# The shared keys of all chunks as one unit on column tiles, repeated by transfers through DRAM

## The diff under test

Eight units become five: the queries of chunks 0 and 1, the keys of all four chunks, and the queries of chunks 2 and 3. The key unit projects each shared key once, on 32 columns of the array, chunk c on column tile c, so that its 128 rows are (chunk, d, g). It has a rope table of its own, loaded into `aux`. In AG it is split into high and low part (on VectorE, behind the last unit), both parts are stored to DRAM, and every load into `four` reads the keys from there, each row repeated for four heads. In AL it is stored to DRAM, GpSimd clears `kz` after the last scores of AG, and four transfers write the rows of each group. The masks by group are gone, and so are the dense key weights. The values are computed one chunk per unit instead of one in two.

```diff
+        UNITS = (0, 1, None, 2, 3)
+        KEYS = UNITS.index(None)
+        def rotated(m):
+            return rope_t[:, (m + 3) % 4]
 SyncE
+            def store_own_keys(to, src, done):
+                sp.dma_start(to.rearrange("d g (c s) -> c (d g) s", c=NC), src).then_inc(done, 16)
+            def load_group_keys():
+                sp.wait_ge(q["kn"], WAS[AL]["kn"] + 1)
+                store_own_keys(scr_l, own_keys, s_lk)
+                sp.wait_ge(s_clear, 1)
+                sp.wait_ge(s_lk, 16)
+                for g in range(NG):
+                    sp.dma_start(kz[g:P:NG, g], scr_l[:, g].unsqueeze(0).broadcast_to([G, D, T])).then_inc(s_kz[g], 16)
 load_four
-                for part, high, low, side in (("k", k_high, k_low, 1), ("q", q_high, q_low, 0)):
+                if a == AG and k == 0:
+                    for i, kind in enumerate(("kh", "kl")):
+                        sp.wait_ge(q[kind], was[kind] + 1)
+                        store_own_keys(scr_g[i], k_high[:, i * CH:(i + 1) * CH].bitcast(F32), s_gk[i])
+                parts = (("q", q_high, q_low, 0),) if a == AG else (("k", k_high, k_low, 1), ("q", q_high, q_low, 0))
...
+                if a == AG:
+                    for i in range(4):
+                        if k == 0 and i < 2:
+                            sp.wait_ge(s_gk[i], 16)
+                        sp.dma_start(four[i:P:4, k % 2, 1].bitcast(F32),
+                                     scr_g[i % 2, :, g, cols].unsqueeze(0).broadcast_to([G, D, S]))\
+                            .then_inc(s_four[k % 2], 16)
 GpSimd
+            pool.wait_ge(q["sc"], WAS[AG]["sc"] + 2 * NS * len(PASSES))
+            nc.gpsimd.memset(kz, 0.0).then_inc(s_clear, 1)
             normed_heads(AL)
 VectorE, normed_heads
-                for m in range(2 * NC):
+                for m, c in enumerate(UNITS):
...
+                    if m == KEYS:
+                        dve.wait_ge(s_rope_own, 16 * a)
+                        table = rope_own
...
+                    if a == AG and m == KEYS + 2:
+                        dve.wait_ge(q["kn"], was["kn"] + 1)
+                        nc.vector.tensor_copy(k_high[:, 0:CH], own_keys).then_inc(q["kh"], 1)
+                        dve.wait_ge(q["kh"], was["kh"] + 1)
+                        nc.vector.tensor_tensor(k_high[:, CH:2 * CH], own_keys, k_high[:, 0:CH].bitcast(F32),
+                                                ALU.subtract).then_inc(q["kl"], 1)
 VectorE, local_attention
-                group_keys(AL, *PASSES[1])
...
-                    if n % 2 == 0 and n // 2 + 2 < len(PASSES):
-                        group_keys(AL, *PASSES[n // 2 + 2])
 TensorE, normed_heads
+                        pe.wait_ge(n_z, normed(n, NC - 1 if m == KEYS else c))
...
-                        mm(bank(pair(a, m)), ws[0], ch(z, c))
-                        mm(bank(pair(a, m) + 1), ws[1], ch(z, c)).then_inc(q["mm"], 1)
+                        for i in range(2):
+                            to = bank(pair(a, m) + i)
+                            if m == KEYS:
+                                for cc in range(NC):
+                                    ins = mm(to[32 * cc:32 * cc + 32], wk[i], ch(z, cc))
+                            else:
+                                ins = mm(to, wq[i], ch(z, c))
+                        ins.then_inc(q["mm"], 1)
 TensorE, local_attention
-                        pe.wait_ge(q["kz"], was["kz"] + CB + n // 2)
+                        pe.wait_ge(s_kz[g], 16)
```

More of the change, by code:

```diff
@@ L69 @@
 OUT_WEIGHTS = ("a_wo", "g_wo", "r_wo")
-DENSE = ("g_wq", "g_wqr", "l_wq", "l_wqr", "r_wq", "r_wk", "l_wk", "l_wkr")
+DENSE = ("g_wq", "g_wqr", "l_wq", "l_wqr", "r_wq", "r_wk")
 WCOLS = [
@@ L83 @@
          ("dense", P), ("by_head", P), ("sel_d", 2 * 32), ("per_head", P), ("part", 2),
-         ("ones", 128), ("head", 128), ("offdiag", 128), ("first_row", P), ("keep", P), ("keep_s", P), ("band", W_L), ("group", G),
+         ("ones", 128), ("head", 128), ("offdiag", 128), ("first_row", P), ("keep", P), ("keep_s", P), ("band", W_L),
          ("near", P * (2 * KT - 1))]
@@ L130, in build @@
         fm = sb("fm", [P, 128], F32)
-        g_kv = sb("g_kv", [P, 2 * P + KVH * D], F32)
+        g_kv = sb("g_kv", [P, 3 * KVH * D], F32)
         rq, _, q_low, _ = again(("rq", [P, half_room], F32), [("rq_ahead", [P, T], F32), ("q_low", [P, T], F32R),
@@ L139, in build @@
         aux = sb("aux", [P, 6 * CH], F32)
+        rope_own = aux[:, 2 * CH:4 * CH].rearrange("p (k s) -> p k s", k=2)
+        own_keys = aux[:, 4 * CH:5 * CH]
         mxq = sb("mxq", [P, B, G * KT], F32)
@@ L227, in build @@
         scr_q = nc.dram_tensor("scr_q", (B, 3, NG, D, G, S), BF16, kind="Internal").ap()
+        scr_g = nc.dram_tensor("scr_g", (2, D, NG, T), F32, kind="Internal").ap()
+        scr_l = nc.dram_tensor("scr_l", (D, NG, T), F32, kind="Internal").ap()
         scr_k = nc.dram_tensor("scr_k", (B, NG, D, 3, G, SL), BF16, kind="Internal").ap()
@@ L238, in build @@
         s_rope = sem("rope_loaded")
+        s_rope_own = sem("rope_of_shared_keys_loaded")
+        s_gk = [sem(f"shared_key_part_stored{i}") for i in range(2)]
+        s_lk = sem("shared_keys_stored")
+        s_clear = sem("group_keys_cleared")
+        s_kz = [sem(f"group_keys_loaded{g}") for g in range(NG)]
         s_set = sem("memory_set")
@@ L338, in build @@
         )
-        GLOBAL_COUNTS = dict(mm=8, t=8, rot=8, sq=8, var=8, ln=8, r=8, q=4, kn=4, qh=4, kh=4, ql=4, kl=4, v=4, vf=4, sc=144, ex=144, mk=40,
+        GLOBAL_COUNTS = dict(mm=5, t=5, rot=5, sq=5, var=5, ln=5, r=5, q=4, kn=1, qh=4, kh=1, ql=4, kl=1, v=4, vf=4, sc=144, ex=144, mk=40,
                              pv=72, oc=8, sel=2, whole=3, den=2, ld=2, r0=2, u=2, rv=2, each=8, o=5)
@@ L343, in build @@
                              each=8, o=5)
-        LOCAL_COUNTS = dict(GLOBAL_COUNTS, kz=9, qh=0, kh=0, ql=0, kl=0, sc=32, ex=32, mk=16, pv=16, oe=4, oc=4, o=6)
+        LOCAL_COUNTS = dict(GLOBAL_COUNTS, qh=0, kh=0, ql=0, kl=0, sc=32, ex=32, mk=16, pv=16, oe=4, oc=4, o=6)
         WAS = {a: {k: sum(n.get(k, 0) for n in (WINDOW_COUNTS, GLOBAL_COUNTS, LOCAL_COUNTS)[0:a]) for k in q}
@@ L428, in pair, with wait_rotated_used @@
             return 2 * ((m + (2 if a == AG else 1)) % 3)
+        UNITS = (0, 1, None, 2, 3)
+        KEYS = UNITS.index(None)
+        def rotated(m):
+            return rope_t[:, (m + 3) % 4]
+        def wait_rotated_used(eng, a, m):
+            if m == 4:
+                eng.wait_ge(q["q"], WAS[a]["q"] + 1)
         def wait_source(eng, n, c):
@@ L610, in rope_load, with own_rope_load @@
                 sp.dma_start(rope, rope_q[i].rearrange("k p s -> p k s")).then_inc(s_rope, 16)
+            def own_rope_load(i, u):
+                sp.wait_ge(s_lin, outputs(u, NC - 1))
+                sp.dma_start(rope_own, rope_k[i].rearrange("k p s -> p k s")).then_inc(s_rope_own, 16)
+            def store_own_keys(to, src, done):
[7 more added lines that the diff above has]
+                    sp.dma_start(kz[g:P:NG, g], scr_l[:, g].unsqueeze(0).broadcast_to([G, D, T])).then_inc(s_kz[g], 16)
             def load_queries(k, i):
@@ L678, in load_four @@
                     sp.wait_ge(q["sc"], was["sc"] + 2 * NS * (k - 1))
-                for part, high, low, side in (("k", k_high, k_low, 1), ("q", q_high, q_low, 0)):
+                if a == AG and k == 0:
[3 more added lines that the diff above has]
+                parts = (("q", q_high, q_low, 0),) if a == AG else (("k", k_high, k_low, 1), ("q", q_high, q_low, 0))
+                for part, high, low, side in parts:
                     for kind, src in (("h", high), ("l", low)):
@@ L694, in _ @@
             sp.dma_start(own[INTER:P], own[0:INTER]).then_inc(s_ws, 16)
+            own_rope_load(0, U_AW)
             load_four(AG, 0)
-            sp.wait_ge(q["t"], WAS[AG]["t"] + 2 * NC)
+            sp.wait_ge(q["t"], WAS[AG]["t"] + len(UNITS))
             rope_load(1)
@@ L700, in _ @@
                 load_four(AG, k)
+            own_rope_load(1, U_AG)
+            load_group_keys()
             shares(0)
@@ L735, in normed_heads @@
                 was = WAS[a]
-                for m in range(2 * NC):
-                    c, rt_ = m // 2, rope_t[:, m % 4]
+                for m, c in enumerate(UNITS):
+                    rt_ = rotated(m)
                     pool.wait_ge(q["r"], was["r"] + m + 1)
[L739 to L744, removed]
+                    to, done = (own_keys, "kn") if m == KEYS else (ch(qd, c), "q")
+                    nc.gpsimd.tensor_tensor(to, rt_[:, 0], rt_[:, 2], ALU.mult).then_inc(q[done], 1)
+                    if a == AG and c in (0, 1):
                         query_high(c)
-                    if a == AG and m in (2, 4):
-                        query_low(AG, m // 2 - 1)
+                    if a == AG and (m == KEYS or c == 1):
+                        query_low(AG, 0 if m == KEYS else 1)
             def query_high(c):
@@ L764, in later_parts @@
```

(94 more changed lines are left out.)

14 lines of the change are left out of this document (removed).

## What the kernel has to compute

```python
HD, H, KVH, WIN = 8, 16, 4, 32
def global_latent_attn(x, wq, w_kv_down, w_k_up, w_v_up, wo):
    q = split_heads(x @ wq, H)
    latent = x @ w_kv_down
    k = split_heads(latent @ w_k_up, KVH)
    v = split_heads(latent @ w_v_up, KVH)
    q, k = (rope(q, BASE_G), rope(k, BASE_G))
    q, k = (qk_norm(q), qk_norm(k))           # x * rsqrt(mean(x * x, last axis) + 1e-6)
    k, v = (repeat_kv(k), repeat_kv(v))       # each key head serves four query heads
    ...                                       # causal sdpa, merge heads, @ wo
def local_gqa_attn(x, wq, wk, wv, wo):
    q, k = split_heads(x @ wq, H), split_heads(x @ wk, KVH)
    ...                                       # the same, with 0 <= i - j < WIN
x = x + global_latent_attn(rmsnorm(x, norm1_w), ...)
x = x + local_gqa_attn(rmsnorm(x, norm2_w), ...)
```

## Baseline

| | |
|---|---|
| median of 3 runs | 935.87 us (931.87 to 938.95) |
| the profiled execution | 933.26 us, span 931.5 us |
| TensorE matmuls busy | 877.6 us (94%) |
| ScalarE busy | 534.2 us (57%) |
| VectorE busy | 531.7 us (57%) |
| GpSimd busy | 173.5 us (19%) |
| chain that ended last | PE 63%, ACT 20%, DVE 7%, issue 5%, DMA 2% |
| 164 to 194 us (units of AG) | PE 25.12, DVE 23.20, ACT 18.18, POOL 15.51 us busy |
| 347 to 373 us (units of AL) | PE 25.33, DVE 18.38, ACT 14.58, POOL 7.83 us busy |
| 373 to 411 us (attention of AL) | PE 35.54, DVE 31.27, ACT 27.73, POOL 9.27 us busy |

### Its profile

The page is one execution under the profiler, slowest core; times in us unless marked ns, Lnnn a source line. Parts: engine busy times, 40 slices in busy tenths (PEclk is TensorE's granted clock), DMA queues, the critical chain, the costliest instruction groups (busy, mean ns, idle before and its releaser), DMA issues.

```text
span 931.5 us, 18622 instructions
## 1 busy us (share of the span) xinstructions
PE 877.6 (94%) x7816; PEld 411.2 (44%) x7816; DVE 531.7 (57%) x863; ACT 534.2 (57%) x771; POOL 173.5 (19%) x180
## 2 busy tenths in 40 slices
PE   7799989889999989998999899998899999999998
PEld 3567753423333334664443444443433333444443
DVE  4466735833243367786565635546788886243554
ACT  6035446589999946763766541237577665454121
POOL 3101030480001003340011140000334341014000
PEclk9999999979999999999999999999999999999999
DMA  8653241032111000000000046400222110005641
GB/s 205 224 142 113 59 172 69 12 125 91 46 69 68 1 1 1 4 4 1 1 0 1 1 112 142 113 0 1 91 91 86 54 46 2 0 1 115 140 120 38
DMA packets 22892, 59.69 MB, mean 64 GB/s; under 512 B 6892, under 2 KB 7340, under 8 KB 21388
## 3 DMA queue, kind: packets, MB, share of 16 engines
q1 hardware_dynamic: 21836, 56.29, 20.3%
q10 hardware_dynamic: 972, 2.20, 0.8%
HBM read 36.91 MB, written 4.55 MB: 45 GB/s over the span
## 4 chain that ended last, share of the span: by engine, by line
PE 63%; ACT 20%; DVE 7%; issue 5%; DMA 2%; SPq 1%; POOL 1%; ACTq 0%; DVEq 0%; POOLq 0%
PE ps L1745 62%; ACT work L1031 10%; ACT nrr L890 2%; ACT nrr L892 2%; ACT nsq L883 1%; DMA stf<-aux 1%; DVE mxq L1332 1%; ACT work L971 1%; ACT work L1060 1%; DVE work L1385 1%; DVE work L1381 1%; ACT nrr L900 1%; ACT nrr L897 1%; DVE work L1382 1%; POOL work L719 0%
## 5 line engine op out<-in xcount | busy, mean ns | idle before, releaser
L1745 PE MATMUL ps<-work,vbuf 64*32 64x128 f32 (+6 forms) x2992 | 187.8, 401 | 1.9 <-ACT work L971 1.2
L1745 PE MATMUL ps<-hz,wsb 128*128 128x512 f32 (+1 forms) x352 | 158.7, 600 | 7.0 <-ACT work L1132 4.4
L1031 ACT ACTIVATE work<-ps 128x1024 f32<-128x1024 f32 x144 | 132.3, 1501 | 1.4 <-PE ps L1745 1.4
L1745 PE MATMUL ps<-four 32*128 32x512 f32 (+3 forms) x768 | 108.0, 417 | 2.9 <-ACT work L1031 1.1
L1745 PEld LDWEIGHTS ps<-four 32*128 32x128 f32 x768 | 54.5, 185 | 109.9 <-issue 52.0
L1745 PEld LDWEIGHTS ps<-hz,wsb 128*128 128x128 f32 (+1 forms) x352 | 61.8, 187 | 83.6 <-issue 68.0
L1139 ACT ACTIVATE work<-ps 128x512 f32<-128x512 f32 x48 | 28.7, 597 | 117.4 <-PE ps L1745 117.4
L1745 PE MATMUL ps<-bsb 128*64 128x512 bf16 (+1 forms) x386 | 84.0, 386 | 11.4 <-DVE mxq L1332 3.2
L1093 ACT ACTIVATE work<-ps 128x1024 f32<-128x1024 f32 x72 | 73.6, 1024 | 36.5 <-PE ps L1745 36.4
L1429 DVE TENSOR_TENSOR work<-work,csb 128x1024 f32<-128x1024 f32 (+1 forms) x40 | 41.4, 1035 | 87.0 <-ACT work L1031 87.0
L1745 PE MATMUL ps<-work,wsb 128*128 128x512 f32 (+1 forms) x176 | 87.0, 603 | 1.0 <-DVE work L1659 1.0
(11 more groups left out here) (210 smaller groups left out, 1233.1 us busy)
## 6 DMA issues: line engine op xcount, KB each, us to landing
stf<-scr_w SPq DMA_DIRECT2D x32, 256.0 KB, 4.5
stf<-scr_w SPq DMA_DIRECT2D x64, 128.0 KB, 3.3
four<-k_high SPq DMA_DIRECT2D x32, 128.0 KB, 2.0
four<-k_low SPq DMA_DIRECT2D x32, 128.0 KB, 2.0
four<-q_high SPq DMA_DIRECT2D x32, 128.0 KB, 2.0
four<-q_low SPq DMA_DIRECT2D x32, 128.0 KB, 2.1
stf<-scr_q SPq DMA_DIRECT2D x12, 192.0 KB
wsb<-in_w SPq DMA_DIRECT2D x1, 2192.0 KB, 12.7
```

The source lines that it names most:

```text
L1031: nc.scalar.activation(probs_of(n)[:, 2 * k:2 * k + 2].rearrange("p h s -> p (h s)"), two(slot(2 * n + k)), ACT.Exp, scale=SCALE).then_inc ...
L1745: return nc.tensor.matmul(o, l, r, start=start, stop=stop, skip_group_check=True)
```

## Measured

New time over old: 1.0187, so slower.

The changed kernel takes 953.98 us (median of 4 runs, 951.7 to 957.88), the kernel before on the same chip 934.33 us (4 runs, 931.87 to 938.95). The ratio is 1.0187, with a 95% interval of 1.0137 to 1.0236: slower, by 1.4 to 2.4%.

What follows compares the result with a forecast made beforehand. TensorE was taken to set the pace of the units in both grouped-head stages. Saving 18.2 us there, less 3.6 (global) and 4.5 us (local) for the keys' way through DRAM, nets 10.1 us: 925.7 us, range 919 to 933.

Steps and rivals of the forecast that it cites:

- step 3: Keys passing through DRAM behind the units: stores and loads give back 3.6 us in the global stage, 4.5 us in the local.
- step 4: Hole before the first scores: may lower TensorE's clock for a moment, hidden by the exponentials bounding the global stage; no cost counted.
- Step 1: Units of both grouped-head stages: 3.0 us each, three fewer per stage, 9.1 us a stage, 18.2 us saved in all.
- Step 2: Key unit's projection on TensorE: four column tiles of 32 overlap, about 2.4 us, near a query unit's 1.9 us.
- Step 5: GpSimd's clearing of 8192 columns falls beside the end of the global stage; nothing counted for it.
- The prediction's own sentence on the other side: Transfers queue 8 us or more per stage, the hole lowers the local attention's clock: 940 us; over 1% slower given 0.07.

## Looking back

### Why the prediction was wrong

The forecast was 925.7 us, range 919 to 933; the kernel takes 953.98 us against 934.33 before, ratio 1.0187 (1.0137 to 1.0236).

**The main cause** is that the keys now travel to DRAM and back while TensorE has nothing else to do. It stands still for 16.7 us ahead of the global scores and for 9.0 us ahead of the local ones, and in the second wait its granted clock falls to 0.50 (1.2 GHz) and stays there for the first 25 us of the local attention, which takes 48.5 us in place of 38.0. With the round trip left out and the five units kept, four of ten runs take 921.1 to 923.6 us, the profiled one among them with the local attention at full clock; the other six take 930.7 to 936.8 us at a lower mean clock, and none of those was profiled. Matmuls that only keep TensorE busy in the two waits bring 954 us down to 942 and the local attention to 37.9 us; with the transfers spread over all DMA engines as well and the fillers sized to the shorter waits the kernel takes 933.89 us. And in the kernel before, a store that nobody reads and TensorE's wait of 8.7 us for it ahead of the local scores are enough for a local attention of 51.9 us and 960.47 us in all. The clock's part is about 10.5 of the 18 us between the two traces; the rest is the wait in the global stage (net 5.5 us) and 2.3 us ahead of the changed code that no experiment follows. From 10.1 us less, as forecast, to 18.3 us more between the traces are 28.4 us: 16.8 of them are the transfers and what hangs on them (step 3), 10.5 the clock in the local attention (step 4), 2.3 lie ahead of the change, and the rest, 1.2 us the other way, is spread over the units, the global attention and the end.

**Step 1, the pace of the units: right.** The prediction took 3.0 us for each of three units that go, 9.1 us a stage. From the first to the last unit, by the start of VectorE's multiplication by the rope table, it is 12.9 us in place of 23.1 in the global stage and 12.9 in place of 21.2 in the local one, 10.2 and 8.3 us less. (The seven steps of the local stage of the kernel before, from 347.47 to 368.64 us, start at the first unit and not, as the prediction has it, at the second.)

**Step 2, four column tiles cost about what one full array does: right, and too cautious.** Estimated 2.4 us for the key unit, measured 1.9 us.

**Step 3, the size of the transfers: wrong, a term mis-sized by far.** The prediction gave back 3.6 and 4.5 us. It took 2.0 us each for a store and a load from copies between SBUF tiles with 32 rows in front, and about 3 and 4.5 us in the local stage. Measured on the chain are 8.08 and 7.06 us, and 5.82 and 5.27 us. From the last unit's rope product to the first scores it takes 21.0 us in place of 5.3 (global) and 13.4 in place of 4.2 (local): 15.7 and 9.2 us given back. These transfers have a dimension of 4 outermost, and while they ran alone the DMA engines were busy to a share of 0.25. Laid out with 32 in front the share was 0.99 while the stores ran, and the load of the local stage took 2.80 us; the ratio falls to 1.0084. The row of 2.0 us had another shape and went from SBUF to SBUF, and neither was asked of it; the one of 4.5 us was a load from DRAM of the right size, and came near the 5.27. The 4.5 us for the whole local stage do not follow from their own terms either: a store of 3 and a load of 4.5 us less a lead of 6 is 1.5 us. And the lead was counted from the last unit, for which the first scores do not wait: in the kernel before they start at 372.8 us, the last two units' products on GpSimd at 373.0 and 374.4 us. Against the 3.6 and 4.5 us of the forecast these 15.7 and 9.2 us are 16.8 us more, the largest part of the miss.

**Step 4, what the hole does to the clock: wrong, put at nothing where it cost 10.5 us.** The prediction said that a low clock for a moment would be hidden by the exponentials. In the global stage a low clock was nothing new: every kernel profiled here has it at 0.50 for some 6 to 10 us during the first scores or right behind them, the kernel before from about 193 to 203 us although TensorE's longest wait there is 1.6 us. What it costs there, and whether the exponentials hide it, no run shows by itself. For the local stage the low clock was put at nothing without a reason, and there the attention has TensorE busy for 35.5 us of 38. There a low clock lengthens everything, and it did not last a moment but 25 us, 33 us with wide transfers, and 35 us in the kernel before with one wait added. The prediction's own sentence on the other side named this path, with transfers of 8 us or more and a low clock in the local attention, and priced it at 940 us; it gave it too little weight (0.07) and too small a price.

**Step 5, GpSimd's clearing costs nothing: right.** It takes 6.9 us beside the end of the global stage, and the kernel without the round trip, which keeps it, starts its local attention 171.0 us behind the first global scores, where it was 180.0 us before: 9.0 us less, about the 8.3 us that the units save there.

The Trainium skill, "TensorE: Matmul & The Clock Gate", section "What's actually happening", has the two levels and says that activity releases the throttle and that idling brings it back; the traces agree (0.50 and 1.00; fallen in the waits of 16.7, 9.0 and 3.3 us). It also puts the penalty of getting warm at under 1% of a typical kernel. Here a single fall cost 10.5 us of 951.7, 1.1%, as the work behind it kept TensorE busy but the clock came back only after 25 us.

### What to carry to other kernels

Taking work off an engine that sets the pace pays only if the data that replaces it comes in time: price a round trip through DRAM from a row of the same shape and the same memories, and look at how many DMA engines its outermost dimension lets work. Ask of every new wait of TensorE which stage follows: ahead of one that TensorE bounds, the low clock that it leaves can cost more than the wait. Shortening the wait brings back its own length (953.98 to 946.11 us with wide transfers) but not the clock, which a hole of 3.3 us lost as fully as one of 9. Cheap filler matmuls as long as the hole kept the clock up; fillers that ended 3.3 us too soon brought nothing.

### What the runs showed of the hardware

- The granted clock fell in a hole of 3.3 us as in one of 9, and came back only after 25 to 35 us of local attention (row tiles of 32 x 64, each 0.24 us at full clock), in four kernels. In the global attention, with its larger matmuls, it was back at 1.00 some 10 us after the first scores: 200.6 to about 210 us in the changed kernel.
- The clock fell without a long hole too: in the global stage of the kernel before TensorE was busy for 1.32 of the 3 us from 190 to 193 us, with no wait over 1.6 us, and from 194 us on the clock was at 0.50.
- The kernel with wide transfers starts its local scores 9.6 us earlier than the changed one (370.2 against 379.8 us) and ends them only 7 us earlier: the low clock lasts 33 us in place of 25. Why the clock's return differs by 8 us is open.
- A transfer of 256 KB to DRAM took 5.8 us with 4 in front; four of 256 KB each with 32 in front took 4.5 us behind their last issue, 6.1 us from their first.
- Four column tiles of 128 x 32 worked so well beside each other that the same 512 columns for four chunks cost 1.9 us, a quarter of the 7.5 us at full width.
